# Split fp32r factors for a score bias, row sums of two chunks in one region, a value bias folded into an output bias, and a new order of tokens

### What does this kernel compute?

```python
def _L0_gnn_ref(x, adjacency, W_q, b_q, W_k, b_k, W_v, b_v, w_g, b_g):
    Q, K, V = ((x @ W + b).reshape(B, N, 8, 32) for W, b in ((W_q, b_q), (W_k, b_k), (W_v, b_v)))
    scores = jnp.einsum('bihd,bjhd->bhij', Q, K) / jnp.sqrt(jnp.float32(32))
    a = x @ w_g[:D]
    c = x @ w_g[D:]
    soul_bias = a[:, :, None] + c[:, None, :] + b_g
    scores = scores + (soul_bias + jnp.log(adjacency + 1e-9))[:, None, :, :]
    attn = jax.nn.softmax(scores, axis=-1)
    return jnp.einsum('bhij,bjhd->bihd', attn, V).reshape(B, N, D) + x
# _L1_gnn_ref: one-head attention masked by adj, then a layer norm
# _L2_gnn_ref: one-head additive attention masked by adj
def _L3_gnn_ref(x, adj, Wq, bq, Wk, bk, Wv, bv, Wo, bo, gamma, beta):
    q, k, v = ((x @ W.T + b).reshape(b_, n, 8, 32).transpose(0, 2, 1, 3) for ...)
    logits = jnp.einsum('bhqd,bhkd->bhqk', q, k) / np.sqrt(32)
    logits = logits + jnp.log(jnp.clip(adj, 1e-8, None))[:, None, :, :]
    attn = jax.nn.softmax(logits, axis=-1)
    out = jnp.einsum('bhqk,bhkd->bhqd', attn, v).transpose(0, 2, 1, 3).reshape(b, n, d)
    return _layer_norm(x + out @ Wo.T + bo, gamma, beta)
```

### What does the change do?

In layer 0 the two bias vectors of a group are no longer written by ScalarE straight into two 128-column tiles, transposed in four fp32 pieces and copied out whole by VectorE. ScalarE writes them to a small tile, GpSimd splits each into a high and a low part and spreads them over four columns of each head strip (the new token a_split), TensorE transposes two pieces, and ScalarE writes both factors as fp32r with a scale and a bias for each partition. The 32 bias matmuls have four rows in fp32r where they had two in fp32. The row sums of both chunks now go into one 128-column region (by a stationary tile that picks row c of a strip), so that VectorE transposes 128 columns and not 256. The value bias of layer 3 is multiplied by the output weights once (the new token s_vec.0.4) and added with the output bias; the copy of the values from PSUM moves from VectorE to ScalarE and has no addition in it. GpSimd's additions of a bias (a_bias, c_bias) and the first step of p_mask, which had one operation, get a second one. ORDER is a new list.

```diff
--- before.py
+++ after.py
@@ -29,72 +29,72 @@
 SCALE0 = float(HD) ** -0.5
 SCALE1 = float(D) ** -0.5
 
-COLUMNS = ["b0q", "b0k", "b0v", "b1q", "b1k", "g1", "be1", "b2", "q2", "k2", "b3q", "b3k", "b3o"]
+COLUMNS = ["b0q", "b0k", "b0v", "b1q", "b1k", "g1", "be1", "b2", "q2", "k2", "b3q", "b3k", "b3v", "b3o"]
 SCALARS = ["b0g", "qb2", "kb2"]
-SPREAD = ["b3v", "g3", "be3"]
+SPREAD = ["g3", "be3"]
 
 
 
 ORDER = """
-    a_hi.0.1 a_hi.0.0 s_vec.0.1@0 p_scale.0.0 s_vec.0.3@1 s_vecout.0.3 a_lo.0.0 a_lo.0.1 w0_hi.0.0 w0_hi.0.1
-    w0_lo.0.0 w0_hi.0.2 a_hi.1.0 a_lo.1.0 s_vecout.0.1 a_V.0.1@1 a_vout.0.1 a_V.0.0@0 w0_lo.0.1 a_hi.1.1
-    a_Q.0.0@2 a_Q.0.1@3 a_qout.0.0 w0_lo.0.2 a_lo.1.1 a_K.0.0@1 a_vout.0.0 a_K.0.1@2 a_kout.0.0 a_kout.0.1
-    a_rows.0.0@0 a_bias.0.0 a_qout.0.1 w_hi.0.0 A_score.0.0 a_rowsout.0.0 a_V.1.1@0 a_vout.1.1 a_Q.1.0@3
...
-    c_ohi.2.0 c_olo.2.0 C_div.3.1 c_ohi.3.0 c_O.2.0@1 c_olo.3.0 c_stats.2.0 c_O.3.0@0 c_stats.3.0 c_centre.2.0
-    c_ohi.3.1 c_olo.3.1 c_guess.3.0 c_centre.3.0 c_O.3.1@2 c_guess.2.0 c_stats.3.1 c_zn.1.0 c_centre.3.1
-    c_zn.2.0 c_guess.3.1 c_zn.3.1 c_zn.3.0""".split()
+    a_hi.0.0 a_hi.0.1 s_vec.0.3@0 w0_hi.0.0 p_scale.0.0 s_vec.0.1@1 a_lo.0.0 s_vecout.0.1 a_lo.0.1 w0_lo.0.0
+    a_V.0.1@1 w0_hi.0.1 a_V.0.0@2 a_vout.0.1 w0_hi.0.2 w0_lo.0.1 a_hi.1.1 a_lo.1.1 a_hi.1.0 w0_lo.0.2 a_Q.0.0@1
+    a_qout.0.0 a_Q.0.1@3 a_qout.0.1 a_vout.0.0 s_vecout.0.3 a_K.0.0@0 a_lo.1.0 a_K.0.1@1 w_hi.0.0 a_split.0.0
+    a_kout.0.1 a_V.1.0@2 a_kout.0.0 a_rows.0.0@3 a_hi.2.0 a_K.1.1@1 a_rowsout.0.0 a_kout.1.1 a_V.1.1@0 a_Q.1.1@3
+    w_lo.0.0 A_score.0.0 a_hi.2.1 A_score.0.1 a_vout.1.0 A_max.0.1 a_hi.3.0 a_qout.1.1 A_max.0.2 a_vout.1.1
+    a_hi.3.1 a_split.1.0 s_qk.0.0@0 a_rows.1.0@3 a_lo.3.1 s_vec.0.2@2 a_lo.3.0 s_qkout.0.0 A_exp.0.1
...
+    C_div.2.0 C_turn.3.1@3 c_O.1.0@0 C_turn.3.3@2 C_turn.3.0@1 C_mul.3.1 c_bias.3.0 c_stats.1.0 c_ohi.2.1
+    C_mul.3.0 c_guess.1.0 c_centre.1.0 c_ohi.2.0 c_V.3.0@3 c_olo.2.0 C_mul.3.3 c_olo.2.1 c_zn.1.0 c_vout.3.0
+    C_out.3.1@2 C_out.3.0@3 C_div.3.1 C_div.3.0 c_O.2.0@0 c_ohi.3.1 c_olo.3.1 c_O.3.1@2 c_stats.2.0 c_centre.2.0
+    c_ohi.3.0 c_stats.3.1 c_guess.2.0 c_olo.3.0 c_O.3.0@3 c_zn.2.0 c_stats.3.0 c_guess.3.1 c_guess.3.0
+    c_centre.3.1 c_centre.3.0 c_zn.3.1 c_zn.3.0""".split()
@@ -157,7 +157,7 @@
         tiles = psum[:, 0:R * BANK].rearrange("p (r c g j) -> p r c g j", r=R, c=C, g=G)
         general = [psum[:, (4 + b) * BANK:(5 + b) * BANK] for b in range(BANKS)]
 
-        ident, ones = sb("ident", [P, P]), sb("ones", [P, HD])
+        ident, picks = sb("ident", [P, P]), sb("picks", [P, C, HD])
         columns = sb("columns", [P, len(COLUMNS) * C + len(SCALARS)])
         spread = sb("spread", [P, len(SPREAD), D])
         col = lambda name, c: columns[:, COLUMNS.index(name) * C + c:COLUMNS.index(name) * C + c + 1]
@@ -175,6 +175,7 @@
         W0_split = {"V": split("W0v", D + 2), "Q": split("W0q"), "K": split("W0k")}
         W1qk_split, W1c_split, W2T_split = split("W1qk"), split("W1c", D + 2), split("W2T", D + 2)
         W3_split = {"Q": split("W3q"), "K": split("W3k"), "V": split("W3v"), "O": split("W3o")}
+        b3o_all = sb("b3o_all", [P, C])
         b0k_scaled, b3k_scaled = sb("b0k_scaled", [P, C]), sb("b3k_scaled", [P, C])
         u1, r1 = sb("u1", [P, C]), sb("r1", [P, 1])
         cqk2, csum2 = sb("cqk2", [P, 2]), sb("csum2", [P, 1])
@@ -198,13 +199,18 @@
         prob, probT = ([room(w, q) for q in range(GROUPS)] for w in (w0, w1))
 
 
-        cols = per_group("cols", [P, G, 2, P])
-        factors = per_group("factors", [P, 2, G, P])
+
+
+        K_BIAS = 4
+        sides, sides_hi = per_group("sides", [P, G, 2]), per_group("sides_hi", [P, G, 2], fp32r)
+        cols = per_group("cols", [P, G, P])
+        factors = per_group("factors", [P, 2, G, P], fp32r)
+        a_lanes, c_lanes = sb("a_lanes", [P, 1]), sb("c_lanes", [P, 1])
 
         negmax = sb("negmax", [P, R, C * G])
         expS = sb("expS", [P, EXPS, C * G, P])
         pT = sb("pT", [P, OUTS, C, G, P])
-        turned, inverse, inverseT, outT = (sb(n, [P, 2, w]) for n, w in (("turned", C * P), ("inverse", C * 4),
+        turned, inverse, inverseT, outT = (sb(n, [P, 2, w]) for n, w in (("turned", P), ("inverse", C * 4),
                                                                         ("inverseT", C * P), ("outT", C * P)))
 
         nm, total, rtotal = ({k: per_group(f"{n}{k}", [P, G]) for k in "12"} for n in ("nm", "total", "rtotal"))
@@ -331,12 +337,23 @@
                     gate.wait_ge(*end_of("b_hi", q, n))
                     start(eng.tensor_tensor(loT[q][:, :, n, :], xT[q][:, :, n, :], hiT[q][:, :, n, :].bitcast(fp32),
                                             ALU.subtract)).then_inc(done[kind], 1)
+                elif kind == "a_split":
+                    gate.wait_ge(cleared, 1)
+                    gate.wait_ge(*end_of("a_vout", q, 0))
+                    gate.wait_ge(*end_of("a_vout", q, 1))
+                    link(start(eng.tensor_copy(sides_hi[q][:, :, :], sides[q][:, :, :])))
+                    repeated = lambda ap: ap.unsqueeze(2).broadcast_to([P, G, R, 2])
+                    lanes = cols[q][:, :, :].rearrange("p g (r l) -> p g r l", r=R)
+                    start(eng.tensor_copy(lanes[:, :, :, 0:K_BIAS:2], repeated(sides_hi[q][:, :, :].bitcast(fp32))))
+                    start(eng.tensor_tensor(lanes[:, :, :, 1:K_BIAS:2], repeated(sides[q][:, :, :]),
+                                            repeated(sides_hi[q][:, :, :].bitcast(fp32)), ALU.subtract))\
+                        .then_inc(done[kind], 1)
                 elif kind == "a_bias":
                     gate.wait_ge(*end_of("a_lo", q, 0))
                     gate.wait_ge(*end_of("a_lo", q, 1))
                     gate.wait_ge(columns_loaded, 16)
                     for c in range(C):
-                        ins = start(eng.tensor_scalar(xT[q][:, c], xT[q][:, c], col("b0v", c), None, ALU.add))
+                        ins = start(eng.tensor_scalar(xT[q][:, c], xT[q][:, c], col("b0v", c), 1.0, ALU.add, ALU.mult))
                     ins.then_inc(done[kind], 1)
                 elif kind == "A_res":
                     gate.wait_ge(*end_of("a_bias", q))
@@ -345,9 +362,10 @@
                     start(eng.tensor_tensor(xT[q][:, :, n, :], xT[q][:, :, n, :], src, ALU.add)).then_inc(done[kind], 1)
                 elif kind == "p_mask":
                     gate.wait_ge(adj_loaded[q], 16)
-                    link(start(eng.tensor_scalar(far1[q][:, :, :], adj[q][:, :, :], 0.0, None, ALU.is_equal)))
+                    link(start(eng.tensor_scalar(far1[q][:, :, :], adj[q][:, :, :], 0.0, -MASKED1, ALU.is_equal,
+                                                 ALU.mult)))
                     gate.wait_ge(*end_of("s_vecout", 0, 1))
-                    start(eng.tensor_scalar(far1[q][:, :, :], far1[q][:, :, :], -MASKED1, r1[:, 0:1], ALU.mult, ALU.add))
+                    start(eng.tensor_scalar(far1[q][:, :, :], far1[q][:, :, :], r1[:, 0:1], 1.0, ALU.add, ALU.mult))
                     start(eng.tensor_scalar(far2[q][:, :, :], adj[q][:, :, :], -1.0, MASKED2, ALU.add, ALU.mult))\
                         .then_inc(done[kind], 1)
                 elif kind == "w_lo":
@@ -358,9 +376,10 @@
                 elif kind == "c_bias":
                     gate.wait_ge(*end_of("c_lo", q, 0))
                     gate.wait_ge(*end_of("c_lo", q, 1))
-                    gate.wait_ge(columns_loaded, 16)
+                    gate.wait_ge(*end_of("s_vecout", 0, 4))
                     for c in range(C):
-                        ins = start(eng.tensor_scalar(xT[q][:, c], xT[q][:, c], col("b3o", c), None, ALU.add))
+                        ins = start(eng.tensor_scalar(xT[q][:, c], xT[q][:, c], b3o_all[:, c:c + 1], 1.0, ALU.add,
+                                                      ALU.mult))
                     ins.then_inc(done[kind], 1)
                 elif kind == "c_olo":
                     gate.wait_ge(*end_of("c_ohi", q, n))
@@ -409,19 +428,29 @@
                     start(act(qT[q][:, n], by_graph(ps_of[f"{kind[0]}_Q", q, n]), ACT.Identity,
                               bias=col("b0q" if kind[0] == "a" else "b3q", n))).then_inc(done[kind], 1)
                 elif kind in ("a_kout", "c_kout"):
-                    gate.wait_ge(const_made, 2)
+                    gate.wait_ge(const_made, 3)
                     gate.wait_ge(*end_of(f"{kind[0]}_K", q, n))
                     bias = b0k_scaled if kind[0] == "a" else b3k_scaled
                     start(act(kT[q][:, n], by_graph(ps_of[f"{kind[0]}_K", q, n]), ACT.Identity, scale=SCALE0,
                               bias=bias[:, n:n + 1])).then_inc(done[kind], 1)
                 elif kind == "a_vout":
                     gate.wait_ge(columns_loaded, 16)
-                    gate.wait_ge(cleared, 1)
                     gate.wait_ge(*end_of("a_V", q, n))
                     ps = ps_of["a_V", q, n]
```

(109 more changed lines are left out.)

72 lines of the change are left out of this document (19 added, 53 removed).

### Where does the old version spend its time?

The page is one execution under the profiler, slowest core; times in us unless marked ns, Lnnn a source line. Parts: engine busy times, 40 slices in busy tenths (PEclk is TensorE's granted clock), DMA queues, the critical chain, the costliest instruction groups (busy, mean ns, idle before and its releaser), DMA issues.

```text
span 159.4 us, 4278 instructions; the slowest of 8 cores (156.9 to 159.4 us)
## 1 busy us (share of the span) xinstructions
PE 141.9 (89%) x1664; PEld 128.2 (80%) x1664; DVE 116.4 (73%) x302; ACT 96.5 (61%) x328; POOL 64.4 (40%) x88
## 2 busy tenths in 40 slices
PE   5959999999999999999979789999999999977700
PEld 5949889889898899999968679898997998867500
DVE  5040127666896998588896969485879999999983
ACT  3235469749678089357487987787196782922310
POOL 1308069992892424665033423708006930011300
PEclk9985899999999999999999999999999999999985
DMA  4899981000000000000000000000000001000013
GB/s 79 177 288 295 291 251 41 6 0 4 0 2 4 2 4 0 4 0 6 0 0 0 2 4 0 0 0 4 0 4 0 4 2 70 0 0 6 0 66 132
DMA packets 4244, 6.97 MB, mean 44 GB/s; under 512 B 512, under 2 KB 3072, under 8 KB 4096
## 3 DMA queue, kind: packets, MB, share of 16 engines
q1 hardware_dynamic: 4080, 6.69, 14.6%
q10 hardware_dynamic: 144, 0.01, 0.1%
HBM read 5.65 MB, written 1.05 MB: 42 GB/s over the span
## 4 chain that ended last, share of the span: by engine, by line
PE 74%; DVE 13%; DMA 5%; ACT 2%; issue 2%; SPq 1%; POOL 0%; DVEq 0%
PE psum L675 59%; PE psum L678 15%; DMA w<-w_in 5%; DVE row L601 2%; DVE pT L526 2%; DVE row L609 2%; DVE w L624 1%; ACT xT L459 1%; DVE stats L576 1%; DVE factors L509 1%; SPq L280 1%; DVE far L620 1%; DVE inverseT L542 1%; DVE rstd L590 1%; DVE rsquare L588 1%
## 5 line engine op out<-in xcount | busy, mean ns | idle before, releaser
L432 ACT ACTIVATE expS<-psum,negmax 128x128 f32<-128x128 f32 x128 | 36.2, 408 | 9.9 <-DVE negmax L514 7.1
L328 POOL TENSOR_TENSOR loT<-xT,hiT 128x256 fp32r<-128x256 f32 x24 | 17.5, 740 | 46.6 <-ACT hiT L394 46.4
L514 DVE TENSOR_REDUCE negmax<-psum 128x4 f32<-128x512 f32 x32 | 20.4, 683 | 6.1 <-PE psum L675 6.0
L526 DVE SCALAR_TENSOR_TENSOR pT<-adjT,psum 128x512 f32<-128x512 f32 x32 | 21.2, 683 | 4.6 <-PE psum L678 4.4
L678 PE MATMUL psum<-ident,expS 128*128 128x128 f32 x128 | 18.7, 279 | 0.3
L678 PEld LDWEIGHTS psum<-ident,expS 128*128 128x128 f32 x128 | 14.0, 140 | 2.5 <-ACT expS L432 0.4
L675 PE MATMUL psum<-pT,v 128*32 128x128 f32 x256 | 13.1, 276 | 0.9 <-DVE pT L526 0.9
L368 POOL TENSOR_TENSOR loT<-outT,hiT 128x256 fp32r<-128x256 f32 x8 | 5.8, 732 | 18.1 <-ACT hiT L473 18.1
L675 PE MATMUL psum<-pT,ones 128*32 128x128 f32 x256 | 12.9, 273 | 0.0
L394 ACT ACTIVATE hiT<-xT 128x256 fp32r<-128x256 f32 x24 | 9.7, 421 | 4.0 <-DMA xT<-xT_in 2.9
L675 PE MATMUL psum<-kT,qT 32*128 32x128 f32 x256 | 11.6, 296 | 0.0
(11 more groups left out here) (168 smaller groups left out, 403.7 us busy)
## 6 DMA issues: line engine op xcount, KB each, us to landing
xT<-xT_in SPq DMA_DIRECT2D x4, 256.0 KB, 8.7
w<-w_in SPq DMA_DIRECT2D x2, 512.0 KB, 8.7
w<-w_in SPq DMA_DIRECT2D x1, 1024.0 KB, 10.7
w<-w_in SPq DMA_DIRECT2D x1, 769.0 KB, 10.0
out<-row SPq DMA_DIRECT2D x3, 256.0 KB, 2.4
adjT<-adjT_in SPq DMA_DIRECT2D x4, 128.0 KB, 8.8
adj<-adj_in SPq DMA_DIRECT2D x4, 128.0 KB, 8.1
spread<-spread_in SPq DMA_DIRECT2D x1, 384.0 KB, 11.2
```

Source lines behind the costliest of these rows:

```text
L328: start(eng.tensor_tensor(loT[q][:, n], xT[q][:, n], hiT[q][:, n].bitcast(fp32), ALU.subtract))\
L432: last = start(act(expS[:, t % EXPS, m, :], tiles[:, n, m // G, m % G, :], ACT.Exp, bias=negmax[:, n, m:m + 1]))
L514: start(eng.reduce_max(negmax[:, n, :], tiles[:, n].rearrange("p c g j -> p (c g) j"), axis=AX.X, negate=True)).then_inc(done[kind], 1)
L526: start(eng.scalar_tensor_tensor(out=pT[:, t % OUTS].rearrange("p c g i -> p c (g i)"), in0=merged(adjT[q][:, :, :]), scalar=least, in1=ps ...
```

### What were the times without the change?

| what | value |
|---|---|
| median of 3 runs | 161.11 us (160.85 to 162.37) |
| the profiled execution's own time | 160.9 us |
| span of the profiled (slowest) core | 159.4 us; the eight cores lie between 156.9 and 159.4 |
| PE busy | 141.9 us, 89% of the span |
| PEld busy | 128.2 us, 80% |
| DVE busy | 116.4 us, 73% |
| ACT busy | 96.5 us, 61% |
| POOL busy | 64.4 us, 40% |
| the chain that ended last | PE 74%, DVE 13%, DMA 5%, ACT 2%, issue 2% |

### What was predicted before the run?

TensorE, busy for 141.9 of 159.4 us, was taken to bound the kernel. From 161.1 us, 2.8 us came off TensorE's work and 1.0 us off the end and the gap, giving 157.3 us, range 154.3 to 161.0.

### Did it help?

The kernel now needs 4.9% less time.

The changed kernel takes 153.26 us (median of 4 runs, 152.87 to 154.66). Its ratio to the kernel before is 0.951, 95% interval 0.943 to 0.959: 8 us less, where 3.8 us were forecast. Executions of one kernel fall into a fast and a slower state; every ratio here compares fast ones alone, while a median is over all, so that a median can lie above what its ratio gives.

The account below looks back on a forecast made before the run.

Parts of the forecast that it names:

- VectorE's relief: VectorE loses factor copy (2.7 us), addition to values (2.7), part of first transpose (about 3.3): 8.7 us, slack in the middle.
- a microsecond or two: The new ORDER list over the whole kernel: could give or take this much, not counted in the sum.
- TensorE's own work: Bias matmuls about 2.4 us less, eight bias transposes 1.2 less, new bias product about 0.8 more: net 2.8 us less.
- The first transpose: VectorE's first transpose of the row sums: nearly half of 7.1 us for 256 columns goes, about 3.3 us.
- The end and the gap: 0.7 us gained at the end, with four transposes in the chain, and 0.3 us in the gap at 80 to 100 us.
- two stretches in which TensorE is idle for long: 80 to 100 us, lacking 2.2 us with VectorE and ScalarE over 80% busy, and the end, where VectorE sets the pace.
- The way to the other side: TensorE waits 1 us per group for factors, via GpSimd's split, and ScalarE delays exponentials: 163 us; chance of slower 0.08.

### Why was the prediction wrong?

The forecast was 157.3 us with a range of 154.3 to 161.0; measured were 153.26 us against 161.1 before, a ratio of 0.951 (0.943 to 0.959). The direction held, the size was half.

**The main cause.** The time fell by 8 us because the new work and the new order fit each other. The new work in the old order took 164.8 us (ratio 1.022), the old work in the new order 163.9 us (1.011), both together 153.3 us. In the new order the new work is worth about 10 us. By the traces (mean span 159.3 us with the old work, 149.8 with the new) 4.3 us are gaps of TensorE that do not arise, 0.6 us the end and 4.6 us its busy time: about 2 us of that are the changed matmuls, and another 2 us, by estimate, that TensorE was busy at the half clock (granted 1.2 and not 2.4 GHz) for 3.1 us and not 7.1. With the old work TensorE waited on every core 3.7 us for VectorE's addition to the last layer's values and 1.3 us for its copy of the bias factors, the two instructions that the new work takes off VectorE. Two parts carry it: with only the copy of the last layer's values put back on VectorE (4 instructions of 0.69 us) the changed kernel lost 5.2 us, with only the old bias path put back 4.7 us.

**The step that failed: the new order left out of the sum, and VectorE's relief called slack.** The forecast summed what each engine gains and gave the new order "a microsecond or two" either way, outside the sum. It also counted VectorE's 8.7 us less work as slack in the middle. Neither is a term by itself: the order alone gave nothing (1.011), and in the old order the whole new work, VectorE's relief in it, made the kernel slower (1.022). Two things in the new order could be seen in the diff. First, the two halves of each group's scores, apart in the old list, are neighbours in the new one, eight times. The unchanged 256 score records fell from 11.6 to 9.5 us in the profile; with the pairing alone in the old order they took 9.4 us, with the halves parted again in the new order 11.6 us. This is 2 us of TensorE that the forecast had not. Second, the list is fitted to which engine does what: in the new one the last layer's values are used so soon that their copy must not stand behind other work. A smaller TensorE time alone did not shorten the kernel. Pairing the scores in the old order saved these 2 us and yet gave 163.6 us, as TensorE's gaps grew by 4.4 us; parting them in the new order gave 163.7 us, 10 us more than the changed kernel.

**TensorE's own work: right in kind, nearly in size.** Forecast was 2.8 us less for the bias matmuls, the bias transposes and the small product. The traces give 2.3 us: 2.1 and 1.2 us saved, 1.0 us added. The bias matmuls fell from 4.2 to 2.0 us as groups of the profile. Putting the bias path back cost 4.7 us, more than the 3.3 us of matmuls and transposes in it; its gaps were 1.0 us longer, and TensorE was busy at the half clock for 5.5 us against 3.1.

**VectorE's relief: the sum too high, its worth too low.** The first transpose gave 2.2 us and not 3.3, since half the columns took 0.31 us against 0.44. Worse, the forecast called VectorE's relief slack in the middle and counted 1.0 us, as TensorE is busy nearly all the time there. The share of busy time hid it: what matters is whether an instruction that TensorE waits for stands behind others. With the values' copy back on VectorE, TensorE waited 3.7 us in two places for a copy of 0.69 us that stood behind a layer norm of another group. In the profiled execution its gaps between matmuls were 3.0 us longer than in the changed kernel (9.0 against 6.0, mean of the cores), and for the same instructions it was busy 2.0 us longer, as the granted clock was 0.95 to 0.97 by core where it had been 0.97 to 0.99. Around the end of the longer wait of 3.3 us, or within a microsecond of it, the clock fell to 1.2 GHz for a stretch on five cores, and stayed at 2.4 GHz up to 148 us on the other three.

**The end and the gap.** The end shrank by 1.5 us (from the last matmul to the end of the span 8.4 us before, 7.0 after), where 0.7 us were forecast. The gaps between matmuls shrank by 1.3 us, 0.3 us forecast. With the row sums in two regions again the end stayed at 7.0 us and the ratio was 0.956 (0.952 to 0.961), so the shorter transpose did not set the end. With the new order alone it was 7.6 us, with the new work alone 8.6, so 0.8 us came from the order and the rest from both together. The forecast also named two stretches in which TensorE is idle for long and passed over a third, the first 20 us, with 3.9 us idle before and 3.2 after (the slowest cores).

**GpSimd: missed.** The second operation ("add, then times 1.0") made 16 instructions of GpSimd take 0.48 us and not 0.92 us each, 7 us in all. The forecast said nothing of it. It mattered little: with one operation again the ratio was 0.960 (0.954 to 0.966), 1.5 us more, and the interval touches that of the changed kernel.

**The way to the other side** was that TensorE waits for the split on GpSimd and for the factors. It did so in the old order (1.6 us for the split, 1.7 us for the factors, 164.8 us in all); in the new order no wait of TensorE for the split shows on any core, and that for the factors is 0.4 us.

**What stays open.** TensorE's other matmuls took 1.1 us less in all. Part of it, by estimate 0.6 us, is the clock, whose mean was 0.968 before and 0.976 after; between 12 and 16 us it was granted at 0.50 to 1.00 in one kernel and at 0.64 to 1.00 in the other, core by core, which one profiled execution each does not settle. Why the granted clock fell after the same wait on some cores and not on others is open. How the remaining microseconds split between single moves of the list was not tried, nor was the folding of the value bias undone, which stayed in when VectorE got the copy back.

### What carries over to other kernels?

Where each engine walks a fixed list, a change of the work and a change of the list are not two terms to be added: undo one and the other may lose its worth. Look in the diff of a list for what becomes a neighbour of what (here the score halves), and for each instruction that the bounding engine waits for, at what stands ahead of it on its engine, not at that engine's busy share. A piece moved off an engine with 25% idle time can be worth several times its duration if it would stand behind other work there. And a wait of TensorE can cost more than its length, when the granted clock falls with it.

### What did the runs show of the hardware?

- Each separate burst of matmuls on 32-row strips cost TensorE about 0.2 to 0.26 us beyond its work, by estimate: 16 bursts took 10.4 us and 8 bursts 8.4 us for the same 256 records in the old order, 10.1 and 8.4 us in the new one. The Trainium skill, "TensorEngine Tiling (Array Packing)", section "Key Properties", says that a change of the tiling mode drains TensorE; the traces agree in so far as each burst has a price, and show nothing of the drain itself.
- A GpSimd tensor_scalar of 128x256 fp32 took 0.92 us with one operation and 0.48 us with two (add, multiply by 1.0). With a comparison as the first operation the second one made it slower, 0.85 to 1.07 us.
- With the values' copy on VectorE, TensorE stood idle for 3.3 us near the end on all eight cores; on five of them the granted clock fell within a microsecond of the end of that wait from 1.00 to 0.50 for a stretch (core 0, 141.3 to 144.7 us, with TensorE busy throughout), and the same instructions took it 2.0 us longer in all (mean of the cores).
- VectorE's transpose took 0.31 us for 128 columns and 0.44 us for 256.
- ScalarE copied 128x512 from PSUM in 0.60 us, VectorE in 0.69 us with an addition and in 0.68 us without.
